# Two sparse attention layers over 8192 nodes: one unrolled pipeline by tiles in place of pair loops and a stage between the layers

### What does this kernel compute?

```python
def attention(h, adj, W, a):           # layer 0 uses W.T, layer 1 uses W
    Wh = h @ W
    e = leaky_relu((Wh @ a[:64])[:, None] + (Wh @ a[64:])[None, :], 0.2)
    scores = where(adj > 0, e, -9e15)
    return elu(softmax(scores, axis=1) @ Wh)
for l in (0, 1):                       # x: (8192, 64) float32
    h = maximum(layernorm(x), 0)
    x = x + attention(h, adj, W[l], a[l])
```

### What was edited?

The loops over pairs are replaced by one list of 13 units (3, 4 or 8 tiles) and 77 unrolled steps, one for a tile and some behind the last. A step of each engine does its part of the stream for tile t, and then whatever falls due for earlier units: list, score, weigh and sum, and for layer 0's finished units scale, ELU, residual, normalization, features and table rows of layer 1. Tile 0's dense row is cut into eight pieces of 1024 columns and put into the steps as well. The adjacency lands in a ring of six parts of 1 MB (before: two tiles of four parts), and signs have six buffers of one part. The first four steps also hold layer 0's features, four groups each. Layer 1 runs in ten jobs, six of 8 tiles and four of 3 or 4. The slots of a job beyond `always` are each gathered only if its longest list reaches them. The general path for inputs that don't fit the lists is run after everything, from the start, where before each layer had its own.

```diff
-QUADS = (2, 15)
-JOBS = (PAIRS, PAIRS + EARLY + QUADS[1] - QUADS[0] + PAIRS - LATE)
+RING = 6
+SIGNS = 6
+CHUNK = 13 * 4 * F
+# Unit(first tile, tiles, slots, search rounds, step at which it is scored)
+UNITS = (Unit(1, 3, 32, 3, 11), Unit(4, 4, 26, 2, 14), Unit(8, 4, 22, 2, 17), Unit(12, 4, 24, 2, 20),
+         Unit(16, 4, 20, 2, 23), Unit(20, 4, 20, 2, 27), Unit(24, 4, 18, 2, 31), Unit(28, 4, 16, 2, 35),
+         Unit(32, 8, 24, 2, 44), Unit(40, 8, 22, 2, 52), Unit(48, 8, 22, 2, 60), Unit(56, 4, 16, 2, 63),
+         Unit(60, 4, 16, 2, 69))
+STEPS = 78
+TAILS = (1, 2, 3, 4, 5, 6, 0, 7, 8, 9, 10, 11, 12)
+SCALED = [35 if u == 0 else last_set(u) + 2 for u in TAILS]
+ADDED = [s + 1 for s in SCALED]
+GROWN = [s + (2 if u == 12 else 3) for u, s in zip(TAILS, SCALED)]
+DENSE_AT = [7 + 3 * k for k in range(8)]
+# layer 1: (first unit, last unit + 1, slots, always)
+LAYER_1 = ((4, 6, 30, 16), (6, 8, 26, 14), (8, 9, 24, 12), (9, 10, 22, 12), (10, 11, 22, 12), (11, 13, 20, 10),
+           (0, 1, 32, 16), (1, 2, 26, 14), (2, 3, 22, 12), (3, 4, 24, 12))
@@ ScalarE @@
-            features(0)
-            sign(0, 0)
-            for p in range(1, 4):
-                sign(p, p % 2)
-            with act.Fori(2, PAIRS // 2) as i:
-                for b in range(2):
-                    sign(i * 2 + b, b)
+            for t in range(1, STEPS):
+                for part in range(PARTS):
+                    if t <= QUADS // PARTS:
+                        g = (t - 1) * PARTS + part
+                        copy_turned(g)
+                        if g:
+                            copy_rows(g - 1, (g - 1) * G4)
+                    if t <= LAST:
+                        sign(t, part)
+                    after_part(t, part)     # exp, elu_exp, turned features, dense pieces that fall due
@@ GpSimd @@
+            def gather(j, behind=False):
+                job = JOBS[j]
+                if j >= 2:
+                    pool.wait_ge(weighted, CHUNKS_TO[j - 1])
+                pool.wait_ge(listed, j + 1)
+                some_slots(j, 0, 3)
+                if behind:
+                    all_in(j - 1)
+                some_slots(j, 3, job.always)
+                pool.wait_ge(counted, j + 1)
+                pool.reg_load(longest, counts[0:1, j:j + 1])
+                most = pool.snap(longest, min_val=0, max_val=4 * PICKS)
+                for k in range(job.always, job.slots):
+                    with pool.If(most > k):
+                        some_slots(j, k, k + 1)
...
+            for j in range(ONES):
+                gather(j)
+                all_in(j)
+                for i in POW_AFTER.get(j, ()):
+                    power_of(i)
+            pool.wait_ge(table_stored, TABLE_1)
+            for j in range(ONES, len(JOBS)):
+                gather(j, j > ONES)
@@ VectorE @@
+            for t in range(1, STEPS):
...
+                if t <= LAST:
+                    search(t)
...
+                    if unit.scored == t:
+                        score(u)
...
+                    if unit.last == t:
+                        make_list(u)
...
+                    if GROWN[i] == t:
+                        grow(i)
+                    if ADDED[i] == t:
+                        finish_0(i)
...
+                    if SCALED[i] == t:
...
+                            scale(u, h)
...
+                        below_zero(i, h, n)
...
+                if t == STEPS - 2:
+                    for j in range(ONES, ONES + 2):
+                        make_list_1(j)
+            finish_table(1)
...
+            def finish_0(i):
+                t0, n = tail_of(i)
+                h = hp[i % 2][:, 0:n * F]
+                elu_add(i, h, t0, n, xs)
+                dve.drain()
+                here = by_tile(xs[:, cols(t0, F, n)], n)
+                dve.tensor_reduce(row_sum[:, t0:t0 + n], here, AX.X, ALU.add)
+                dve.drain()
+                dve.scalar_tensor_tensor(by_tile(h, n), over_features(row_sum[:, t0:t0 + n], n), -1.0 / F, here, ALU.mult, ALU.add)
+                dve.drain()
+                dve.tensor_tensor(room[:, 0:n * F], h, h, ALU.mult)
+                dve.drain()
+                dve.tensor_reduce(var[:, t0:t0 + n], by_tile(room[:, 0:n * F], n), AX.X, ALU.add)
+                dve.drain()
+                dve.tensor_scalar(var[:, t0:t0 + n], var[:, t0:t0 + n], 1.0 / F, EPS, ALU.mult, ALU.add).then_inc(spread_ready, 1)
```

More of the change, by code:

```diff
@@ L71, with last, picks @@
-G_PIECE = len(TILE_0_LAST) + len(PIECES_1) + 1
-ALPHA, NEG, EPS = 0.2, -9000000000000000.0, 1e-5
+RING = 6
+SIGNS = 6
+SLOTS = 32
+MOST = 8
+PICKS = 128
+CHUNK = 13 * 4 * F
+G4 = 4
+QUADS = TILES // G4
+@dataclass(frozen=True)
+class Unit:
+    first: int
+    n: int
+    slots: int
+    rounds: int
+    scored: int
+    @property
+    def last(self):
+        return self.first + self.n - 1
+    @property
+    def picks(self):
+        return 8 * self.rounds
+@dataclass(frozen=True)
+class Job:
+    layer: int
+    first: int
+    n: int
+    slots: int
+    always: int
+    unit: int
+    kept: tuple
@@ new lines, with halves, chunks_of @@
+LAYER_1 = ((4, 6, 30, 16), (6, 8, 26, 14), (8, 9, 24, 12), (9, 10, 22, 12), (10, 11, 22, 12), (11, 13, 20, 10),
+           (0, 1, 32, 16), (1, 2, 26, 14), (2, 3, 22, 12), (3, 4, 24, 12))
+for lo, hi, slots, always in LAYER_1:
+    JOBS.append(Job(1, UNITS[lo].first, UNITS[hi - 1].last + 1 - UNITS[lo].first, slots, always, -1, (KEPT[lo], KEPT[hi])))
+ONES = len(UNITS)
+def halves(n):
+    return [(h, min(G4, n - h * G4)) for h in range(-(-n // G4))]
+def chunks_of(j):
+    job, out = JOBS[j], []
+    for h, n in halves(job.n):
+        most = CHUNK // (n * F)
+        count = -(-job.slots // most)
+        size = -(-job.slots // count)
+        out += [(h, n, s, min(s + size, job.slots)) for s in range(0, job.slots, size)]
+    return out
@@ L75, in build @@
+CHUNKS_TO = [sum(len(chunks_of(k)) for k in range(j)) for j in range(len(JOBS) + 1)]
+ENTRIES = []
+for t in range(1, TILES):
+    for part in range(PARTS):
+        ENTRIES.append((t, part))
+        if part == 1 and t in DENSE_AT:
+            ENTRIES.append((0, DENSE_AT.index(t)))
+STREAM = len(ENTRIES)
+ENTRIES += [(0, PIECES + k) for k in range(PIECES)]
+ENTRY = {e: i for i, e in enumerate(ENTRIES)}
+FEATURE_GROUPS = QUADS + QUADS
+TABLE_0 = 16 * 6
+TABLE_1 = TABLE_0 + 16 * (QUADS + 2)
 def build(nc, x, adj, w0, a0, w1, a1, out):
@@ L113, in build @@
[L113 to L121, removed]
@@ new lines, in build @@
+        hp = [sb(f"hp{b}", [P, MOST * F]) for b in range(2)]
+        room = sb("room", [P, MOST * F])
+        hst = sb("hst", [P, MOST * F])
+        hT = [sb(f"hT{b}", [P, 2 * P]) for b in range(2)]
+        pT = sb("pT", [P, 4 * P])
+        minus_half = sb("minus_half", [P, 1])
+        no_rows = sb("no_rows", [SPAN - PART, ROW])
+        over_n = sb("over_n", [P, 1])
+        power = sb("power", [P, MOST])
+        code = sb("code", [P, PICKS])
+        at_code = sb("at_code", [P, PICKS], U32)
@@ new lines, in build @@
+        bases = {2: sb("bases_2", [P, 16 * MOST]), 3: sb("bases_3", [P, 24 * 3])}
+        work = sb("work", [P, 9 * PICKS])
+        masks, top_bit, valid = (work[:, k * 2 * PICKS:(k + 1) * 2 * PICKS] for k in range(3))
+        bit_at = work[:, 6 * PICKS:8 * PICKS].bitcast(I32)
+        place_of = work[:, 8 * PICKS:9 * PICKS]
+        rest = [work[:, b * WIDTH:(b + 1) * WIDTH] for b in range(2)]
+        beyond = work[:, 0:(MOST + 1) * SLOTS]
+        key = [sb(f"key{i}", [P, 2 * PICKS + MOST]) for i in range(2)]
@@ L143, in build @@
         length = [sb(f"length{b}", [P, 1]) for b in range(2)]
[L144 to L147, removed]
+        counts = sb("counts", [1, len(JOBS)], I32)
+        idx = [sb(f"idx{b}", [P, SLOTS], U32) for b in range(2)]
+        pens = [sb(f"pens{b}", [P, MOST * SLOTS]) for b in range(2)]
+        over = sb("over", [P, 3 * len(JOBS)])
+        over_all = sb("over_all", [P, 1])
@@ L215, in build @@
         dense_block = sem("dense_block")
[L216 to L234, removed]
+        dense_taken = sem("dense_taken")
+        dense_spread = sem("dense_spread")
+        dense_scaled = sem("dense_scaled")
         over_ready = sem("over_ready")
@@ L321, in build @@
+        quads_to = [QUADS + sum(tail_of(k)[1] // G4 for k in range(i)) for i in range(len(TAILS) + 1)]
+        neg_of_dense = 2
         block = ctx.enter_context(nc.Block())
@@ L368, in load @@
-            def load(p, b, slots, before):
-                for c in tiles_of(p):
-                    for part in range(PARTS):
-                        if past(p, 2 - c):
-                            sp.wait_ge(signed[c], (of_c(p, c) - 2) * PARTS + part + 1)
-                        sp.dma_start(ring[c][:, part * PART:(part + 1) * PART],
-                                     adj[tile_rows(p * 2 + c), part * PART:(part + 1) * PART])\
-                            .then_inc(adj_landed[c][part], 16)
```

(162 more changed lines are left out.)

1591 lines of the change are left out of this document (716 added, 875 removed).

### Where does the old version spend its time?

How to read it: one execution, slowest core, us unless ns; L and a number is a source line. 1 busy time by engine, 2 the same in 40 slices (tenths; PEclk the granted TensorE clock), 3 DMA queues, 4 the chain that set the end, 5 groups by cost and what they waited for, 6 DMA issues and landing times.

```text
span 1248.8 us, 17246 instructions
## 1 busy us (share of the span) xinstructions
PE 771.6 (62%) x4134; PEld 576.0 (46%) x4134; DVE 705.5 (56%) x2403; ACT 618.9 (50%) x524; POOL 662.5 (53%) x662
## 2 busy tenths in 40 slices
PE   0564567667676776776767655970422567947766
PEld 0431446345445454544434335960422456835555
DVE  4264545565656566665656568743234345576575
ACT  2865545777787868877777745650202011100011
POOL 2726764654453534424242433036778777777772
PEclk9876778889887878868686777795666768778888
DMA  8899779999999999999999992064000000100011
GB/s 239 168 394 393 301 295 363 353 374 406 406 409 409 406 413 406 412 411 411 411 410 414 411 406 111 29 71 149 11 11 11 12 12 14 25 15 14 12 28 38
DMA packets 89498, 299.18 MB, mean 240 GB/s; under 512 B 50452, under 2 KB 53361, under 8 KB 55908
## 3 DMA queue, kind: packets, MB, share of 16 engines
q1 hardware_dynamic: 71652, 289.70, 60.8%
q0 software_dynamic: 17792, 8.87, 3.9%
HBM read 301.97 MB, written 6.50 MB: 247 GB/s over the span
## 4 chain that ended last, share of the span: by engine, by line
issue 25%; DMA 19%; POOL 16%; PE 16%; DVE 11%; DVEq 4%; POOLq 4%; ACT 4%; SPq 1%; ACTq 0%
POOL both_G L419 16%; DMA ring<-in_adj 15%; PE psS L805 7%; PE psT L822 4%; DMA both_G<-table,slot_idx 4%; ACT both_signs L570 2%; DVEq L977 2%; PE psW L789 1%; DVE code L976 1%; PE psW L745 1%; DVE at_code L978 1%; POOLq L471 1%; POOLq L459 1%; POOLq L442 1%; DVE ring L956 1%
## 5 line engine op out<-in xcount | busy, mean ns | idle before, releaser
L570 ACT ACTIVATE both_signs<-ring,minus_half 128x2048 bf16<-128x2048 int32 x252 | 489.3, 1994 | 55.3 <-DMA ring<-in_adj 50.2
L419 POOL DMA_INDIRECT both_G<-table,slot_idx x372 | 396.3, 1065 | 144.1 <-issue 138.8
L805 PE MATMUL psS<-prod,ident 128*128 128x128 f32 x1200 | 209.1, 354 | 132.3 <-DVE prod L1135 132.3
L805 PEld LDWEIGHTS psS<-prod,ident 128*128 128x128 f32 x1200 | 201.7, 266 | 144.6 <-DVE prod L1135 119.1
L419 POOL DMA_INDIRECT both_G<-table,quad_idx x184 | 209.3, 1137 | 56.6 <-issue 56.6
L822 PE MATMUL psT<-both_signs,both_G 128*128 128x342 bf16 x882 | 173.5, 344 | 77.5 <-ACT both_signs L570 76.4
L558 ACT ACTIVATE pexp<-e 128x48 f32<-128x48 f32 (+3 forms) x51 | 12.5, 246 | 361.9 <-DVE e L1120 361.9
L822 PE MATMUL psT<-both_signs,own_planes 128*128 128x342 bf16 x630 | 129.4, 346 | 63.5 <-ACT both_signs L570 63.4
L430 POOL COPY slot_idx<-lists 128x24 uint32 (+1 forms) x38 | 13.2, 348 | 276.6 <-DVE counts L1058 222.3
L822 PEld LDWEIGHTS psT<-both_signs,both_G 128*128 128x128 bf16 x882 | 85.6, 105 | 156.4 <-ACT both_signs L570 88.2
L1112 DVE TENSOR_TENSOR z<-both_G,wh 128x24 f32<-128x24 f32 (+4 forms) x51 | 11.5, 226 | 212.6 <-POOLq L415 212.5
(11 more groups left out here) (159 smaller groups left out, 1008.3 us busy)
## 6 DMA issues: line engine op xcount, KB each, us to landing
ring<-in_adj SPq DMA_DIRECT2D x252, 1024.0 KB, 14.3
ring<-in_adj SPq DMA_DIRECT2D x2, 4096.0 KB, 15.0
ring<-scores SPq DMA_DIRECT2D x8, 1024.0 KB, 10.2
both_G<-table,slot_idx POOLq DMA_INDIRECT x372
table<-wh SPq DMA_DIRECT2D x8, 528.0 KB
both_G<-table,quad_idx POOLq DMA_INDIRECT x184
xs<-in_x SPq DMA_DIRECT2D x4, 512.0 KB, 6.8
y<-acc SPq DMA_DIRECT2D x2, 512.0 KB
```

Of the source, the lines that this page charges most:

```text
L419: pool.indirect_dma_start(out=G[b][:, k * ROW:(k + 1) * ROW], out_offset=None, in_=tabs[l], in_offset=bass.IndirectOffsetOnAxis(ap=idx[:, ...
L570: act.activation(signs[c][:, part * SPAN:part * SPAN + PART], ring[c][:, part * PART:(part + 1) * PART], ACT.Sign, bias=minus_half[:, :]). ...
L805: done = pe.matmul(psS[b][:, 0:tiles * F], ident[:, :], terms[:, k * tiles * F:(k + 1) * tiles * F], start=(k == 0), stop=(k == slots - 1))
```

### How fast was the old version?

| what | before |
|---|---|
| time, median of 3 (range) | 1243.9 us (1242.83 to 1247.6) |
| profiled execution's own time | 1250.5 us |
| its span | 1248.8 us |
| PE, DVE, ACT, POOL busy | 62%, 56%, 50%, 53% |
| read from memory | 301.97 MB |
| chain of waits, by line | POOL gather L419 16%; DMA ring<-in_adj 15%; PE psS L805 7% |

### What was expected?

The prediction took memory pace to bound the adjacency stream and GpSimd's gathers layer 1. First layer 1 gather near 785 us, plus 330 us of gathers and 30 us behind them, gave 1145 us; predicted 1150 us, range 1080 to 1225.

### Faster or slower?

The edit cost 10.7% of the run time.

| | before | after |
|---|---|---|
| time, median of 4 (range) | 1244.55 us (1242.83 to 1247.6) | 1378.79 us (1377.12 to 1380.0) |
| ratio after / before | | 1.1075, 95% interval 1.1055 to 1.1096 |
| profiled execution's own time | 1250.5 us | 1380.0 us |
| its span | 1248.8 us | 1378.2 us |

A forecast was written before the change was run, and what follows sets the result against it.

The forecast's parts named there:

- The stream ends near 715 us: Adjacency stream: 252 loads and tile 0's 4 MB take about 655 us at 411 GB/s, ending 25 to 30 us earlier.
- the small added work fits: Stream steps: ScalarE's signs take 8 us of a tile's 10.3 us, leaving room for the added small work.
- The start: First four tile steps, now shared by features, signs and encoding: some 50 us before the stream's steady pace.
- The stage between the layers: After the last tile: list, gathers, weighing, sums, residual, features and table store take about 65 us in place of 115.
- Layer 1's gathers: Layer 1: at most 248 gathers, by estimate about 225, at 1.46 us each, 330 us from near 785 us.
- GpSimd still leads: Layer 1: GpSimd needs over 30 us for a job of eight tiles, VectorE and TensorE 25 to 30 us.
- What comes behind the last gather: End of layer 1: the last job's weighing, sums and residual cost some 25 us, entered as 30 in the total.
- 1.5 us a tile: Weighing in layer 1's last job, of four tiles and up to 24 slots: claimed cost for each tile.
- The way to the other side: Fixed engine orders: waits for a unit's score hold up searches and signs, 2 us per tile, near 1260 us; slower 0.11.

### Why was the prediction wrong?

The main cause of the slower kernel: the adjacency stream no longer runs at the memory's pace, because the engines wait for one another inside a step. The last tile is searched 174 us later than before (907.5 against 733.3 us), at 305 and 363 GB/s where 381 and 412 GB/s had been reached, and what the change saves behind the stream, 45 us, does not make up for it. In the unrolled steps every engine has one fixed order, and two parts of it stand between the data and the next codes. Runs showed that both cost time:

- The eight pieces of tile 0 that now stand in the steps. Moved to other steps, they took 87 us from the stretch that they left (tiles 7 to 35) and added 97 us to the other (35 to 63). With a landing room of their own instead of a part of the six-part ring the kernel took 1356 us instead of 1379; with ScalarE's exponential of a piece moved behind the next tile's fourth sign as well, 1331 us. So 48 us come from two waits: a piece holds its ring part, and the loads behind it, until VectorE gets to it (the queue of loads waited 191.5 us for this, eight times), and ScalarE waits for VectorE with two signs behind that wait.
- TensorE's sums of a whole unit of four tiles, mostly 8 to 12 us together ahead of the next tile's codes. With most of layer 0's sums left out on top of those two edits the kernel took 1269 us, 62 us less. The kernel before had as much of this work in its stream (149.0 us against 143.0 after), and its transfers kept a share of 1.02, so it is not the work itself that is new but how it stands in the steps. Its place alone is not it: issued one step later the sums gave 6 us alone and 2 us beside the pieces' own room, and cost 11 us when all of ScalarE's waits had been moved too. Of what was looked at, the size of a block is left: before, 6.3 us stood between the codes of a pair's tiles. That smaller blocks would restore the pace is argued from this; it was not tried.

The Trainium skill ("PSUM — Partial Sum Buffer", section "Engine vs sequencer instructions") says that the queues of ScalarE, VectorE and GpSimd are strictly first in, first out, and that TensorE's products start in program order. The trace agrees for TensorE: it stood idle for 12.46 us, until 438.40 us, at a short product whose accumulator VectorE had not yet emptied, though all four signs of the next tile were done by 437.1 us and their codes stood behind it.

Point by point, as the prediction put it:

- "The stream ends near 715 us": this is the step that failed, for the last tile was searched at 907.5 us. It was the bytes over 411 GB/s, with ScalarE's 8 us of signs in a tile of 10.3 us taken as proof that the small added work fits. (The bytes take 655 us by that sum, and 50 us more make 705, not 715.) Busy time per engine did fit, for no engine was busy for more than 70% of the time, either between tiles 7 and 35 or between 35 and 63. What the sum left out is the chain of waits across engines inside a step: tiles 7 to 35 took 15.1 us each, tiles 35 to 63 11.5 us, where 10.3 had been assumed. It also counted 4 MB for tile 0, but not the 4 MB of score rows that now come with its pieces in the stream. That the ring went from eight parts of 1 MB to six, and the sign buffers likewise, was named as a risk; no run tried it.
- The start, said to cost 50 us before the steady pace: the search of tile 7 began at 162.7 us, 19 us later than before. Sharing the first steps with the features made them 19.5 to 24.2 us long (64.4 us from the search of tile 1 to that of tile 4), and the store of the table stands in the queue of the loads: from 120.5 to 140.4 us that queue issued no load. No run isolates this part.
- The stage between the layers, 65 us in place of 115: right in kind and 11 us short. It measured 76 us against 113.5. As the stream ended so late, layer 1's first gather came at 983.5 us and not at 785.
- Layer 1's gathers, about 225 at 1.46 us: 213 were made, where the two stages of pairs and quads had 261. But their stretch took 394.7 us against 402.0 before and 360 forecast, so most of that gain was missing too. The wrong step here was "GpSimd still leads", which left out what GpSimd itself waits for; its waits from 983 us on, and below them VectorE's wait for TensorE from 907 us on, are these.

```profile
POOL G L458 <- issue: 79.2, 206, 16.7
POOL G L458 <- DVE idx L982: 52.0, 6, 14.9
POOL G L458 <- DMA scores<-scores_t: 13.6, 1, 13.6
```

```profile
DVE acc L1150 <- PE psA L807: 66.2, 8, 10.8
```

(Columns: engine and line, what released it, us in total, times, longest.) GpSimd waits 52 us, and once more for most of 16.7 us, for the list of the next job. VectorE makes that list only at the end of its part of a job, behind the weighing and behind its copy of a product of tile 0, for which it waited 66.2 us in eight jobs. The kernel before had no such wait in layer 1: 79.3 us in 256 short gaps of at most 1.1 us, and 7.8 us of others. That these waits took the gain is read from the two traces; no run removed them.

- What comes behind the last gather, 30 us: it ended at 1351.8 us and the span at 1378.2, so 26 us, against 16 us before: right. (Its "1.5 us a tile" for the weighing is not what the row says. The 1576 ns are of one operation on 1280 elements, which is five slots of four tiles; 24 slots of four tiles come to about 1.9 us a tile by it, an estimate.)
- The way to the other side was named (a fixed order of every engine that holds up searches and signs), at 2 us a tile and 1260 us, with a chance of 11% for a slower kernel. It happened: the stream lost 174 us over 63 tiles, 2.8 us a tile, on top of the 25 to 30 us that it had been forecast to gain, and layer 1 gave back 7 us. The 1260 us don't follow from the forecast's own terms either: 126 us more on 785 us, 248 gathers at 1.46 us and 30 us come to 1303 us. So the mechanism was on the list with too small a price and a far too small chance.

Together: 48 us by the two waits for tile 0's pieces and 62 us by the sums left out bring 1379 to 1269 us, 21 us above the runs of the kernel before beside it (1247.2 us). The last 62 us are not a price of the change in the same sense as the 48, since that kernel also does less work than the one before. What keeps it above: the search of tile 7 still comes 19 us later than before (in all runs it began at 160 to 167 us), and the stretch from tile 7 to 35, at the old 381 GB/s, moves 11 MB more in 29 us more. Of the 87 us by which tile 0's pieces lengthen their stretch, the own room took back 25 and the later exponential 27; no run isolates the other 35. TensorE's wait for VectorE's copy of tile 0's products, 21.3 us in the stream, is a candidate that no run removed.

### What carries over to other kernels?

Before several loops are merged into one unrolled pipeline, write down for a single step what each engine waits for and what stands behind that wait in its queue; sums of busy time say nothing of a chain that crosses from the loads to ScalarE, TensorE, VectorE and back. A buffer ring that feeds the stream should hold nothing that is released late by another engine, and an engine that feeds it should wait for others only behind the work that the stream needs; these two gave 48 us here. Count the bytes that the merge moves into the stream, not only those that it has always had. Two more follow from the traces and were not tried: work that falls due every fourth step is better cut into blocks that fit beside the stream's own work, and lists that another engine waits for are better made first in a step than last.

### What did the runs show of the hardware that was not expected?

Nothing of the hardware itself was new. TensorE's granted clock (the mean of a stretch, as a share of full speed) doesn't order the kernels. Between tiles 7 and 35 it was 0.84 before, with TensorE busy 68% of the time; 0.76 after, with 60%; and 0.82 with the two waits for tile 0's pieces gone, with 65%. Between tiles 35 and 63 of the kernel before it was 0.78, with 71%. The fastest of the changed kernels, with most sums left out, had the lowest mean over its span, 0.74.
